# A four-layer gated cross-attention and expert kernel: five all-engine barriers replaced by waits for producers

**Trace summary.** The page is one execution under the profiler, slowest core; times in us unless marked ns, Lnnn a source line. Parts: engine busy times, 40 slices in busy tenths (PEclk is TensorE's granted clock), DMA queues, the critical chain, the costliest instruction groups (busy, mean ns, idle before and its releaser), DMA issues.

```text
span 878.8 us, 16240 instructions
## 1 busy us (share of the span) xinstructions
PE 725.5 (83%) x4940; PEld 600.7 (68%) x4941; DVE 527.5 (60%) x1505; ACT 451.3 (51%) x1444; POOL 426.6 (49%) x620
## 2 busy tenths in 40 slices
PE   5799998799974999998698988999896999609940
PEld 4478884599953888865688666777664777509940
DVE  4377664356546999964344576777543668754572
ACT  3466753133352666654244249999841777305520
POOL 1568773479866445516000624666523022375365
PEclk9699999999996999999799989999997999758985
DMA  9961107143251000013111131000150000025642
GB/s 284 274 193 49 50 25 245 50 133 120 88 129 48 1 1 1 1 50 95 43 54 45 46 85 47 1 1 2 48 159 0 1 2 1 7 75 171 168 131 72
DMA packets 91382, 65.85 MB, mean 75 GB/s; under 512 B 21156, under 2 KB 82246, under 8 KB 91318
## 3 DMA queue, kind: packets, MB, share of 16 engines
q1 hardware_dynamic: 81924, 45.31, 18.4%
q0 software_dynamic: 6992, 18.63, 6.4%
q10 hardware_dynamic: 2402, 1.12, 0.5%
HBM read 45.82 MB, written 16.68 MB: 71 GB/s over the span
## 4 chain that ended last, share of the span: by engine, by line
PE 25%; ACT 14%; issue 4%; DVE 4%; POOL 4%; DMA 1%; POOLq 0%; SPq 0%; DVEq 0%; ACTq 0%
PE psum L1151 7%; ACT probs L1296 6%; ACT region_c L1296 4%; PE psum L1161 3%; ACT probsT L1302 2%; PE psum L1082 2%; PE psum L1139 2%; POOL sorted_in L2427 2%; PE psum L1062 1%; PE psum L838 1%; PE psum L812 1%; PE psum L708 1%; POOL xn_all L2434 1%; PE psum L783 1%; PE psum L722 1%
## 5 line engine op out<-in xcount | busy, mean ns | idle before, releaser
L1302 ACT ACTIVATE probsT<-psum 128x640 f32<-128x640 f32 x112 | 84.2, 752 | 50.0 <-PE psum L812 49.7
L2127 DVE TENSOR_TENSOR hid<-hid,psum 96x128 f32<-96x128 f32 (+1 forms) x85 | 40.9, 504 | 85.8 <-ACT hid L1479 85.7
L2295 POOL TENSOR_SCALAR tile_var<-tile_mv 128x1 f32<-128x1 f32 x80 | 18.0, 225 | 145.5 <-DVE tile_mv L1560 145.1
L1151 PE MATMUL psum<-xnT,region_r 128*128 128x128 f32 (+1 forms) x644 | 84.0, 284 | 0.5 <-DVE region_r L2134 0.5
L1151 PEld LDWEIGHTS psum<-xnT,region_r 128*128 128x128 f32 (+1 forms) x644 | 78.0, 194 | 1.7 <-issue 0.7
L1479 ACT ACTIVATE hid<-psum 96x128 f32<-96x128 f32 (+1 forms) x85 | 35.8, 449 | 78.6 <-PE psum L1151 78.6
L1296 ACT ACTIVATE probs<-psum,row_max 128x77 f32<-128x77 f32 x256 | 70.9, 412 | 4.4 <-DVE row_max L1723 4.4
L2287 POOL DMA_INDIRECT xn_all<-sorted_out,pos x32 | 31.0, 970 | 77.3 <-DMA sorted_out<-y_out 68.1
L838 PE MATMUL psum<-region_a,probsT 128*128 128x72 f32 (+1 forms) x480 | 63.1, 279 | 1.6 <-DVE x L1564 1.5
L783 PE MATMUL psum<-keys,qT 128*128 128x308 f32 x192 | 61.9, 450 | 2.1 <-DVE qT L1765 0.9
L838 PEld LDWEIGHTS psum<-region_a,probsT 128*128 128x128 f32 x480 | 58.8, 194 | 2.5 <-DVE x L1564 2.5
(11 more groups left out here) (326 smaller groups left out, 2013.1 us busy)
## 6 DMA issues: line engine op xcount, KB each, us to landing
region_b<-in_L_ffn_up_weights POOLq DMA_DIRECT2D x9, 512.0 KB, 4.2
keys<-in_L_ffn_down_weights POOLq DMA_DIRECT2D x9, 512.0 KB, 4.1
region_a<-in_L_ffn_W SPq DMA_DIRECT2D x2, 2048.0 KB
sorted_in<-y_out SPq DMA_DIRECT2D x2, 2048.0 KB, 11.6
region_a<-sorted_in SPq DMA_DIRECT2D x16, 256.0 KB, 2.8
sorted_out<-region_a SPq DMA_DIRECT2D x16, 256.0 KB, 2.4
xin<-sorted_in SPq DMA_DIRECT2D x46, 64.0 KB, 1.8
sorted_out<-y_out SPq DMA_DIRECT2D x46, 64.0 KB, 1.5
```

The lines of the kernel that those rows point to most:

```text
L1151: last = mm(bank(2 * w + k, (i * C + c) * P, (i * C + c + 1) * P, parts=cn), up_now[l][k][:, (2 * i + w) * F + c0:(2 * i + w) * F + c0 + c ...
L1302: last = run(probsT[k][:, :], psum[:, TRANSPOSED:TRANSPOSED + TW], ACT.Copy)
L2127: last = tt(hid[k][0:parts, a:b], hid[k][0:parts, a:b], bank(2 + k, a, b, parts=parts), ALU.mult)
```

**Old kernel.**

- median of 3 runs: 879.47 us (879.02 to 882.7)
- the profiled execution's own time: 880.65 us
- span of its profile: 878.8 us
- TensorE matmul busy: 725.5 us (83%)
- VectorE busy: 527.5 us (60%)
- ScalarE busy: 451.3 us (51%)
- GpSimd busy: 426.6 us (49%)
- mean granted TensorE clock: 0.919 of full speed

**Computes.**

```python
for l in range(4):
    x = x + tanh(g_xattn[l]) * xattn_l(layernorm(x), ctx)
    x = x + tanh(g_ffn[l])   * ffn_l(layernorm(x))
# ffn_0: shared GEGLU expert (128 -> 512 -> 128) + one of 8 routed experts by argmax
# ffn_1: shared SwiGLU expert (128 -> 352 -> 128) + one of 8 routed experts, gated by a sigmoid
# ffn_2: dense, with butterfly products ahead of and behind a GELU
# ffn_3: two of 16 routed experts
```

**Modification.**

`barriers` no longer counts the end of the first keys, of the shared phases and of the routed loops of layers 0 and 1, so that no engine drains or joins there. In their place each consumer waits for what it reads or overwrites: TensorE for the evacuation of the bank that it transposes into (`rel_evac`), for the keys, the values and the bias, for the experts' list (`experts_ready`), for the last routed result (`y_taken`) and the last update of x; ScalarE and GpSimd for the butterfly's result and its memory; SyncE for the values' products. ScalarE normalises the first two tiles of layer 0 in the keys phase, ahead of the tanh and the evacuations, where it did so at the start of the attention. Three counters are renumbered. One barrier stays, at the very end.

```diff
             before = barriers[-1] if barriers else 0
-            joined = kind == "attention" or (kind == "router" and l == 2) or (kind == "shared" and part_ == 1) or (kind == "keys" and l in (1, 2)) or kind == "dense" \
+            joined = kind == "attention" or (kind == "router" and l == 2) or kind == "shared" or (kind == "routed" and l < 2) or kind == "keys" or kind == "dense" \
                 or (kind in ("router", "routed") and l == 3)
...
         RELOADED_1 = 16 * (len(early_loads[0]) + len(late_loads[0]))
+        EXPERTS_READY = {0: 1, 1: 2, 3: 4}
         EXPERTS_3 = 16 * sum(len(v) for v in next_experts.values())
-        LAYER_RSTD = {1: 0, 2: 2}
+        LAYER_RSTD = {0: 0, 1: 1, 2: 3}
         RELOADED_3 = 16 * sum(len(early_loads[l]) + len(late_loads[l]) for l in range(3))
...
                 sp.dma_start(dst, src).then_inc(s["buckets_in"], 16)
-
-            sp.drain().then_inc(s["phase_done"], 1)
 
...
                             .then_inc(s["slots_zeroed"], 16)
-                    sp.wait_ge(s["phase_done"], ENGINES * barriers[no])
                     continue
                 if kind == "attention":
+                    if l == 0:
+                        sp.wait_ge(s["kv_psum"], KV[1]["kv_psum"])
                     if l == 1:
...
                     pe.wait_ge(s["keys_in"], 16 * len(key_loads))
+                if l == 1:
+                    pe.wait_ge(s["y_taken"], before["y_taken"])
                 mm(bank(K_BANK[l], 0, BK), wk[:, :], ctxT[:, :], start=True, stop=True).then_inc(s["kv_psum"], 1)
...
                         pe.wait_ge(s["x_new"], before["x_new"])
+                        pe.wait_ge(s["y_taken"], before["y_taken"])
                     if j >= 8:
...
 
+                if l == 0:
+                    pe.wait_ge(s["queries_in"], 16 * len(query_loads))
+                    pe.wait_ge(s["rel_evac"], 2)
                 if l == 1:
...
                     normalised(2, 0)
-                    pe.wait_ge(s["keys_set_v"], 2)
-                    pe.wait_ge(s["keys_set_a"], 2)
+                    pe.wait_ge(s["keys_set_v"], 3)
+                    pe.wait_ge(s["keys_set_a"], 3)
                     pe.wait_ge(s["v_taken"], V_TAKEN[3] + B)
...
                 elif l == 0:
+                    pe.wait_ge(s["keys_set_v"], 1)
+                    pe.wait_ge(s["keys_set_a"], 1)
+                    pe.wait_ge(s["v_taken"], V_TAKEN[0] + B)
+                    pe.wait_ge(s["bias_ready"], 1)
                     scores_of_both(0)
...
                     if l == 1:
-                        pe.wait_ge(s["keys_set_v"], 1)
-                        pe.wait_ge(s["keys_set_a"], 1)
+                        pe.wait_ge(s["keys_set_v"], 2)
+                        pe.wait_ge(s["keys_set_a"], 2)
                     score(0, 0, 0, 0, True)
...
                         pe.wait_ge(s["x_new"], z["x_new"] + n - 1)
+                    if kind == "shared" and part == 1 and n == 0:
+                        pe.wait_ge(s["x_new"], z["x_new"])
                     for i in range(4):
...
                     pe.wait_ge(s["experts_loaded"], EXPERTS_3)
-                    pe.wait_ge(s["experts_ready"], 2)
+                pe.wait_ge(s["experts_ready"], EXPERTS_READY[l])
                 normalised(0, 0, True)
...
                                kT[:, B // 2 * SK:].rearrange("p (b k) -> p b k", k=SK), ACT.Copy, scale=sel[:, h:h + 1])
-                if l:
-                    last.then_inc(s["keys_set_a"], 1)
+                last.then_inc(s["keys_set_a"], 1)
 
...
                 if l == 0:
+                    act.wait_ge(s["layer_rstd"], LAYER_RSTD[0] + 1)
+                    for t in range(2):
+                        run(xin[t][:, :], x[:, t * D:(t + 1) * D], ACT.Identity, scale=rstd[:, t:t + 1], bias=minus_mean[:, t:t + 1])\
+                            .then_inc(s["xn_ready"], 1)
                     act.wait_ge(s["rel_psum"], 3)
...
 
-                if l < 2:
+                if l == 1:
                     layer_norm(0, 0)
...
                 tail = kind == "shared" and part == 0
+                if kind == "shared" and part == 1 and l == 0:
+                    act.wait_ge(s["down_moved"], 1)
                 for g in groups:
...
                         set_ = key_blocks(l, b // 2)
-                        if l == 1 and b == 2:
+                        if b == 2:
                             set_.then_inc(s["keys_set_v"], 1)
...
                     dve.wait_ge(s["tanh_ready"], 1)
-                    nc.vector.tensor_scalar(bias_x[:, :], bank(1, 0, D), tanh_g[:, 0:1], None, ALU.mult)
+                    nc.vector.tensor_scalar(bias_x[:, :], bank(1, 0, D), tanh_g[:, 0:1], None, ALU.mult).then_inc(s["bias_ready"], 1)
 
...
                 link(nc.vector.tensor_scalar(expert_f[:, 0:n], expert_f[:, 0:n], float(E - 1), None, ALU.min))
-                copy(expert_of[:, 0:n], expert_f[:, 0:n])
+                copy(expert_of[:, 0:n], expert_f[:, 0:n]).then_inc(s["experts_ready"], 1)
 
...
                     dve.wait_ge(s["experts_loaded"], EXPERTS_3)
-                    dve.wait_ge(s["experts_ready"], 2)
+                dve.wait_ge(s["experts_ready"], EXPERTS_READY[l])
                 weights(0, 0)
...
                     link(tt(minus_mean[:, :], mean_var[:, :].rearrange("p (t c) -> p t c", c=2)[:, :, 0], rstd[:, :], ALU.mult))
-                    link(nc.gpsimd.tensor_scalar(minus_mean[:, :], minus_mean[:, :], -1.0, None, ALU.mult))
+                    nc.gpsimd.tensor_scalar(minus_mean[:, :], minus_mean[:, :], -1.0, None, ALU.mult).then_inc(s["layer_rstd"], 1)
                 elif kind == "routed" and l == 0:
 
+                    pool.wait_ge(s["y_psum"], z["y_psum"])
                     load(keys[:, 0:HID], d["L2_ffn_W_conT"])
...
 
+                    pool.wait_ge(s["bias_ready"], 1)
                     fold_half = up_butterfly()
...
                     if l == 0:
+                        pool.wait_ge(s["weights_ready"], z["weights_ready"])
                         nc.gpsimd.tensor_copy(down_T[:, :], down_result).then_inc(s["down_moved"], 1)
...
                 if ends(no):
```

More of the change, by code:

```diff
@@ L216, in flamingo_kernel @@
             "fold_psum", "bias_masked", "bv_ready", "tanh_ready", "x_biased", "vw_first", "vw_rest", "gate_ready", "softmax_done",
-            "combined", "layer_rstd", "keys_set_v", "keys_set_a", "fold_taken", "half_heads_set", "down_moved", "router_in", "nmr_ready", "xn2_ready", "rT_psum", "rT_sbuf", "gated", "experts_ready")}
+            "combined", "layer_rstd", "keys_set_v", "keys_set_a", "fold_taken", "half_heads_set", "down_moved", "router_in", "nmr_ready", "xn2_ready", "rT_psum", "rT_sbuf", "gated", "experts_ready", "bias_ready")}
         xin_loaded = [sem(f"xin_loaded{k}") for k in range(2)]
```

**Predicted.** The prediction took a handful of engines in turn as the bound, TensorE pacing routed loops and shared groups. Waits of 0.7 + 1.8 + 1.8 = 4.3 us, plus half of a possible 1 to 2 us, gave 874.4 us, between 871.0 and 877.8.

**Outcome.** The edit saved 0.82% of the run time.

The changed kernel takes 871.98 us (868.89 to 875.12) against 879.01 us (876.73 to 882.7) for the kernel before: ratio 0.9918, 95% interval 0.9898 to 0.9938, which is 5.4 to 9.0 us less (eight executions of each; the table of before had the first three). The profiled execution took 870.81 us.

A forecast was written before the change was run, and what follows sets the result against it.

The forecast's parts named there:

- Behind the first keys: Layer 0's first transpose: waiting on the last evacuation instead of the barrier lets TensorE start near 22.4, saving 0.7 us.
- The head of the first loop: First routed loop: with tiles loaded earlier, only a register read and one 0.72 us copy follow VectorE's update, saving 1.8 us.
- The rival of several more tiles at half clock: First loop: shifted pauses cost four tiles about 2 us extra each, giving about 884 us; chance of slower 0.04.
- The head of the second loop: Second routed loop: TensorE waits 7.87 us for its tile, a DMA behind the scatter; no gain counted.
- Behind the two loops: After each routed loop TensorE stood 0.90 us, released by SyncE; both gaps go, 1.8 us in all.
- The clock that was hoped for behind the second loop: Two matmuls there took 1.95 us against 1.13 after the first loop; full clock might save 1 to 2 us, half counted.
- That each end lies on TensorE's path, so that the terms add up: At all the counted ends: savings of 0.7 + 1.8 + 1.8 = 4.3 us were expected to reach the kernel's end.

**Why the prediction was right in its direction and wrong in its parts.**

The forecast was 874.4 us, 0.5% faster, from 4.3 us of waits and half of a possible 1 to 2 us of clock. The kernel takes 871.98 us, ratio 0.9918 (0.9898 to 0.9938), some 7 us less. So the forecast fell 2.4 us short. What it left out, 1.5 us of clock at the head of the first loop and at least 1.4 us at the head of the second, is about as much; that the time still lies in its range, which began at 871.0, owes something to the width of that range.

**The main cause.** Three of the five barriers carry the gain: those ahead of and behind the first routed loop and the one ahead of the second. With these three gone and the other two in place the kernel takes 872.07 us, ratio 0.9922 (0.9895 to 0.9949), as much as with all five gone. No one of them does it: the one ahead of the first loop alone gives 0.9988 (0.9965 to 1.0011), the one behind it alone 0.9992 (0.9972 to 1.0011), the one ahead of the second alone 0.9981 (0.9962 to 1.0). The two around the first loop together give 0.9998 (0.9971 to 1.0025). This pair and the third barrier alone add up to 1.8 us, where the three together give 6.9 us; the 5 us between are more than the noise of these three measurements (some 4 us). The three single gains add up to 3.4 us, which by itself the noise would hardly tell from 6.9. The traces show the way: from the last shared product ahead of the first loop to the load of the second loop's first tile it takes 253.9 us in the kernel before, 253.3 with the pair gone, and 249.0 with all three gone. Put back into the changed kernel, the barriers ahead of both loops leave 0.9953 (0.9931 to 0.9974) and those behind both loops 0.9938 (0.9911 to 0.9966): a part of the gain outlasts either group.

**Behind the first keys.** The forecast took off 0.7 us. The gap did shrink from 0.75 to 0.09 us, but with this barrier put back the kernel takes 872.11 us and by its median has its whole gain; its interval (0.9873 to 0.9936) does not tell 0.7 us from nothing. A part of the 3.7 us that the two traces differ by there already stood ahead of the barrier: the second group of 20 value products took 4.13 us before and 2.50 after. It took 2.50 us with this barrier put back, and 4.10 and 4.13 us in two kernels without it, so it does not follow the change.

**The head of the first loop.** The forecast gave 1.8 us, from a first product that would start one register read and one copy behind VectorE's update. It was mis-sized: the start came 2.4 us closer to the update. The idle time ahead of the copies, which the forecast's rows had as 1.18 us, fell to 0.30 us, so that most of it had not been the register read (with 1.18 us for that read and 0.72 for the copy, the forecast's own rows give 1.6 us and not 1.8). The forecast also left out the clock here, having looked for it only behind the second loop: the first 16 matmuls took 3.3 to 3.6 us in all four profiled kernels with this barrier and 2.02 us in all six without it. In the traces of before and after that is 3.9 us together, the largest local piece. The rival of several more tiles at half clock did not come; its sum does not close either, as four tiles at 2 us on top of 874.4 us give 882.4 and not 884.

**The head of the second loop.** The forecast counted nothing, since the row named a DMA behind the scatter as what TensorE waited for. That step failed. SyncE issued that DMA only when GpSimd's drain had ended, and its own waits showed it in the kernel before: 26.7 us for the scatter, then 1.5 us for GpSimd. From the end of the scatter's last issue to the load it took 2.7, 2.7, 3.5, 3.5 and 5.9 us in the five profiled kernels with this barrier, and 1.3 us in all five without it: 1.4 to 4.6 us.

**Behind the two loops.** The forecast gave 0.9 us each, and each start came 1.1 us closer to the last routed product. It read these gaps as released by SyncE. When the first loop started earlier and the barrier behind it stayed, GpSimd released it instead, 3.3 us after its last butterfly operation, and TensorE stood 1.8 and 2.0 us in the two such profiles. The clock that was hoped for behind the second loop comes and goes: with the pause kept, the first two shared products took from 1.12 to 2.00 us in seven profiles, and 1.02 us in the three without it. From those products to layer 2's first key product it took 11.3 to 11.4 us in four of the seven, 9.7 in the other three and 9.5 without the pause. So the 1 to 2 us were a fair size where half clock came, and it came in about half of the profiles.

**That each end lies on TensorE's path, so that the terms add up.** This is the step that failed most. With only the barrier ahead of the first loop gone, the rows at its head were 3.9 us better, and the last routed product came 4.5 us earlier. But GpSimd's last butterfly operation came only 2.4 us earlier, so that GpSimd's drain became the last arrival at the barrier behind the loop, and the shared products there started 3.3 us earlier. At half clock, eight pairs of them then took 1.6 us longer (7.81 us for 6.21 from the first to the eighth), which leaves 1.7 us. The kernel measured 877.11 us against 878.97, 1.9 us less, which its interval does not tell from nothing. With both barriers of the first loop gone, the first shared product behind the loop came 5.5 us earlier (71.5 us after the last one ahead of it instead of 77.0), and 3.8 us of that were left at the end of the scatter's last issue. There GpSimd's drain held the second loop back 4.7 us behind the scatter's landing, where it was 1.5 us in the kernel before, and 0.6 us was left at the load. With the barrier ahead of the second loop gone too, 4.9 us were left. What a loop gains ahead of a barrier counts only as far as that barrier's last arrival moves too.

**What stays open.** Why GpSimd's drain took so differently long in the same place, and whether it did so in the runs that were not profiled, is not shown. With the first loop's two barriers gone the twelve runs fall into two groups: three, at a mean granted clock of 0.921 to 0.925, took 873.3 to 874.3 us, and nine, at 0.911 to 0.918, took 878.4 to 882.6. Runs at the higher clock are the shorter ones in every kernel here, but elsewhere the medians at these two levels lie 2.5 to 4.3 us apart, not 7 (877.4 and 879.9 us in the kernel before). So in three of its runs the pair did gain, by some 4 us; none of those was profiled. In the profiles the drain explains 4.6 of the 7.8 us between the kernel with two and that with three barriers gone, and half clock behind the second loop 1.6. Against these stand 2.1 us by which the first was ahead, and later layers with the same code add 4.0 us, which may be chance. The local pieces of the pair of traces (0.7 + 2.4 + 1.5 + 1.1 + 1.4 + 1.1 = 8.2 us, without the clock behind the second loop) are more than the 7 us measured, but inside its interval.

**What to carry to other kernels.**

Before pricing a barrier at what its slowest visible engine shows, look at every engine's arrival, the queues' own waits among them: a row that says a DMA was waited for may hide that its issuer stood at a barrier. Barriers in a row can absorb each other's gains, as here, so take out neighbouring ones together, and put them back one group at a time to see which counted. A pause ahead of a TensorE loop can cost its own length and a clock that has to come back; read that from the duration of the first group of matmuls behind it, in more than one profile.

**What the runs showed of the hardware.**

- GpSimd's drain is not short. It ended 3.3 us after the last elementwise operation at one barrier, and 1.5 to 4.7 us after the landing of the last indirect DMA at another, while its records show no work. In the changed kernel, without that first barrier, GpSimd's next operation starts 0.07 us after the same last operation (235.81 to 235.88).
- Behind the pause at the first loop's head the granted TensorE clock was 0.50 for the first tile in the kernel before; behind the shorter pauses after the loops it fell in some profiles and not in others (0.50 at one and 1.00 at the other in one and the same execution). The 20 value products ahead of any changed code ran at a granted 1.00 in 2.50 us in the changed kernel, and at 0.57 in 4.10 and 4.13 us in two others with the same code up to there. The kernel before took 4.13 us for them too, and the one with three barriers gone 4.29 us, both with 1.00 in the record, which stays unexplained. The Trainium skill, page "TensorE: Matmul & The Clock Gate", section "Part 1: The HAM clock gate", says that the number of matmuls run at the lower clock differs between runs of the same kernel; the three readings of the same code, once at 1.00 and twice at 0.57, are in keeping with it.
